# Two-layer graph attention on eight cores: the second layer's weights also loaded in transposed layout

## The diff under test

The host also lays out the second layer's weights transposed (`W_cols`, 512x512), and the sync engine loads them in four pieces of 256 KB straight to where the copies used to put them, behind the load of `a12`. The 16 transposes and the four copies are gone, and `weigh_w1` waits for the loads. The lists of all five engines are new; among other things the sync engine issues two tiles of x before the first block of the first layer's weights, where before that block went first. `streams` loses its entry for `turn_w1`.

```diff
-INPUTS = ("xT", "x", "adjT", "W_r", "a_rows", "W_rows", "a12_rows")
+INPUTS = ("xT", "x", "adjT", "W_r", "a_rows", "W_rows", "W_cols", "a12_rows")
...
 ORDER = {
     "tensor": (
-        "first0 project0*3 turn_w1*2 project0 turn_w1*2 turn_a project0*4 weigh_w1 project0 turn_top0 weigh_w1 "
-        "spread_top0 project0 weigh_w1 project0 weigh_w1 project0*2 sum0*2 project0 sum0*5 turn_top0 sum0 spread_top0 "
-        "sum0*22 split_x1 sum0*2 split_x1*2 project1 split_x1 project1 split_x1 project1*2 split_x1*2 project1*2 split_x1 "
...
+        "first0 project0*4 turn_a project0*5 turn_top0 weigh_w1 spread_top0 weigh_w1*3 project0*4 sum0*4 project0 sum0*3 "
+        "turn_top0 spread_top0 sum0*24 split_x1 sum0 split_x1*2 project1*2 split_x1 project1 split_x1*2 project1*2 "
+        "split_x1*2 project1*3 split_x1 turn_top1 split_x1 spread_top1 project1 rows1 split_x1*2 project1*2 split_x1*2 "
...
     "scalar": (
-        "load_w0 split_x*2 load_w0*3 split_x leaky load_adj split_x pick split_x load_adj leaky split_x leaky split_w1 "
-        "turn_w1*2 split_x*2 load_adj leaky*2 load_adj leaky*2 split_x*2 load_adj turn_w1*2 split_x leaky load_adj*2 "
-        "split_x load_adj split_x spread_top0 load_adj weigh0 leaky split_x leaky weigh0*2 split_x low_w1 weigh0 leaky*2 "
...
+        "split_x*2 load_w0*4 split_x*2 leaky*2 split_x load_adj leaky split_w1 split_x leaky load_adj split_x*2 load_adj "
+        "leaky split_x*2 leaky load_adj leaky split_x leaky load_adj split_x load_adj split_x spread_top0 weigh0 low_w1 "
+        "weigh0 load_adj leaky split_x load_adj leaky*2 weigh0*2 split_x load_adj split_x load_adj weigh0 leaky weigh0 "
...
     "vector": (
-        "load_w0 split_x*2 load_w0*3 split_x*4 score*2 split_w1 split_x mask split_x mask score*2 split_x mask split_x "
-        "mask score turn_a score split_x mask score*2 top0 mask split_x turn_top0 split_x spread_top0 mask weigh0 mask "
...
+        "split_x*2 load_w0*4 split_x*3 score*2 split_x score*2 split_x split_w1 mask split_x mask split_x*2 score mask "
+        "score split_x turn_a score*2 mask top0 split_x turn_top0 split_x spread_top0 mask weigh0 mask weigh0 split_x "
...
     "sync": (
-        "load_w0 load_xt*2 load_w0*3 load_xt*4 load_w1 load_xt*10 load_rows*4 store_x1*4 load_rows*4 store_x1*4 "
-        "load_rows*4 load_x1*8 store_x1*4 load_rows*4 store_x1*4 load_x1*8 load_residual*4 store1*2 load_residual*2 "
-        "store1*2 load_residual*2 store1*12 "),
+        "load_xt*2 load_w0*4 load_xt*4 load_w1 load_xt*10 load_rows*4 store_x1*3 load_rows store_x1 load_rows*3 "
+        "store_x1*3 load_rows*2 store_x1 load_rows*2 load_x1*5 store_x1*4 load_rows*2 load_x1 load_rows*2 load_x1*2 "
+        "store_x1*4 load_x1*8 load_residual*4 store1*4 load_residual*4 store1*12 "),
...
-        w1_turned = sem("w1_turned")
-        w1_t_ready = sem("w1_t_ready")
+        w1_t_loaded = sem("w1_t_loaded")
...
                     sp.dma_start(w1_raw[:, k, :], W_rows[k * P:(k + 1) * P, :]).then_inc(w1_loaded, 16)
                 sp.wait_ge(w0_ready, KC)
                 sp.dma_start(a12, a12_rows.rearrange("v h o -> v (h o)")).then_inc(a12_loaded, 16)
+                for q in range(KC):
+                    sp.dma_start(w1_t[:, q, :], W_cols[q * P:(q + 1) * P, :]).then_inc(w1_t_loaded, 16)
 
             def load_rows(b, k):
                 m = b * T + k
...
             def pick_heads(_, __):
                 act.wait_ge(pick_raw_ready, 3)
                 act.activation(pick[:, :, :], pick_raw, ACT.Copy).then_inc(pick_ready, 1)
-
-            def turn_w1(_, q):
-                act.wait_ge(w1_turned, q + 1)
-                act.activation(w1_t[:, q, :], ps_w[q % 2], ACT.Copy).then_inc(w1_t_ready, 1)
 
             def low_w1(_, __):
                 act.wait_ge(wa_done, KC)
...
                     mm = pe.transpose(ps_a[:, q, :], a12[:, q * P:(q + 1) * P], ident[0:2, 0:2])
                 mm.then_inc(a12_turned, 1)
 
-            def turn_w1(_, q):
-                pe.wait_ge(w1_loaded, 16 * KC)
-                if q >= 2:
-                    pe.wait_ge(w1_t_ready, q - 1)
-                for k in range(KC):
-                    mm = pe.transpose(ps_w[q % 2][:, k * P:(k + 1) * P], w1_raw[:, k, q * P:(q + 1) * P], ident[:, :])
-                mm.then_inc(w1_turned, 1)
-
             def weigh_w1(_, k):
                 if k == 0:
-                    pe.wait_ge(w1_t_ready, KC)
+                    pe.wait_ge(w1_t_loaded, 16 * KC)
                     pe.wait_ge(a_cols_ready, 1)
                 for q in range(KC):
                     mm = pe.matmul(ps_wa[:, k, :], w1_t[:, q, k * P:(k + 1) * P], a_cols[:, q, :, :].rearrange("p v h -> p (v h)"),
...
     T, KC = nodes // P, D // P
     shared = {"W_r": L0_gnn_W_r, "a_rows": np.broadcast_to(np.asarray(L0_gnn_a).reshape(1, -1), (P, L0_gnn_a.shape[0])),
               "W_rows": np.asarray(L1_gnn_W).transpose(1, 0, 2).reshape(D, -1),
+              "W_cols": np.asarray(L1_gnn_W).transpose(0, 2, 1).reshape(-1, D),
               "a12_rows": np.stack([np.asarray(L1_gnn_a1), np.asarray(L1_gnn_a2)])}
     shared = {name: np.ascontiguousarray(arr) for name, arr in shared.items()}
     maps = []
```

More of the change, by code:

```diff
@@ L22 @@
     "tensor": (
[15 rows of a table removed]
-    "scalar": (
-        "load_w0 split_x*2 load_w0*3 split_x leaky load_adj split_x pick split_x load_adj leaky split_x leaky split_w1 "
-        "turn_w1*2 split_x*2 load_adj leaky*2 load_adj leaky*2 split_x*2 load_adj turn_w1*2 split_x leaky load_adj*2 "
-        "split_x load_adj split_x spread_top0 load_adj weigh0 leaky split_x leaky weigh0*2 split_x low_w1 weigh0 leaky*2 "
[19 rows of a table removed]
-    "vector": (
-        "load_w0 split_x*2 load_w0*3 split_x*4 score*2 split_w1 split_x mask split_x mask score*2 split_x mask split_x "
-        "mask score turn_a score split_x mask score*2 top0 mask split_x turn_top0 split_x spread_top0 mask weigh0 mask "
[13 rows of a table removed]
-    "gpsimd": (
[9 rows of a table removed]
[13 rows of a table added]
+    "scalar": (
+        "split_x*2 load_w0*4 split_x*2 leaky*2 split_x load_adj leaky split_w1 split_x leaky load_adj split_x*2 load_adj "
+        "leaky split_x*2 leaky load_adj leaky split_x leaky load_adj split_x load_adj split_x spread_top0 weigh0 low_w1 "
+        "weigh0 load_adj leaky split_x load_adj leaky*2 weigh0*2 split_x load_adj split_x load_adj weigh0 leaky weigh0 "
[18 rows of a table added]
+    "vector": (
+        "split_x*2 load_w0*4 split_x*3 score*2 split_x score*2 split_x split_w1 mask split_x mask split_x*2 score mask "
+        "score split_x turn_a score*2 mask top0 split_x turn_top0 split_x spread_top0 mask weigh0 mask weigh0 split_x "
+        "mask split_x weigh0*2 mask low_w1 split_x mask weigh0*2 divide0 mask score*2 divide0*2 score mask score divide0 "
[11 rows of a table added]
+        "norm_last "),
+    "gpsimd": (
[8 rows of a table added]
     "sync": (
-        "load_w0 load_xt*2 load_w0*3 load_xt*4 load_w1 load_xt*10 load_rows*4 store_x1*4 load_rows*4 store_x1*4 "
-        "load_rows*4 load_x1*8 store_x1*4 load_rows*4 store_x1*4 load_x1*8 load_residual*4 store1*2 load_residual*2 "
-        "store1*2 load_residual*2 store1*12 "),
+        "load_xt*2 load_w0*4 load_xt*4 load_w1 load_xt*10 load_rows*4 store_x1*3 load_rows store_x1 load_rows*3 "
+        "store_x1*3 load_rows*2 store_x1 load_rows*2 load_x1*5 store_x1*4 load_rows*2 load_x1 load_rows*2 load_x1*2 "
+        "store_x1*4 load_x1*8 load_residual*4 store1*4 load_residual*4 store1*12 "),
 }
@@ L126, in streams @@
         "pick": [(0, 0)],
-        "turn_w1": [(0, k) for k in range(KC)],
         "spread_top0": batches,
@@ L170, in streams, with program @@
     }
-def program(nc, xT, x, adjT, W_r, a_rows, W_rows, a12_rows, out, x1_d):
+def program(nc, xT, x, adjT, W_r, a_rows, W_rows, W_cols, a12_rows, out, x1_d):
     B, N, D = x.shape
@@ L291, in program @@
         emin = [ps_four[:, i, :] for i in range(3)]
-        ps_w = [ps_y[:, i, :] for i in range(2)]
         ps_a = ps_ax[:, 0:2 * KC].rearrange("p (k v) -> p k v", k=KC)
@@ L863, in _ @@
             run("scalar", {"load_adj": load_adj, "load_w0": load_w0, "split_x": split_x, "leaky": leaky, "split_w1": split_w1, "pick": pick_heads,
-                 "turn_w1": turn_w1, "low_w1": low_w1, "spread_top0": weigh_start,
+                 "low_w1": low_w1, "spread_top0": weigh_start,
                  "weigh0": weigh0, "elu": elu, "norm0": norm0, "norm1": norm1, "split_x1": split_x1, "scores1": scores1,
@@ L1314, in sums1 @@
                 mm.then_inc(gated, 1)
-            run("tensor", {"first0": first0, "project0": project0, "turn_a": turn_a, "turn_w1": turn_w1, "weigh_w1": weigh_w1, "turn_top0": lambda b, _: turn_top(b), "turn_top1": lambda b, _: turn_top(B + b),
+            run("tensor", {"first0": first0, "project0": project0, "turn_a": turn_a, "weigh_w1": weigh_w1, "turn_top0": lambda b, _: turn_top(b), "turn_top1": lambda b, _: turn_top(B + b),
```

## What the kernel has to compute

```python
def layer0(h, adj, W_r, a):                   # h: 16 x 1024 x 512, adj: 16 x 1024 x 1024
    Wh_r = leaky_relu((h @ W_r).reshape(B, H, N, d), 0.2)          # H = 8, d = 64
    e = Wh_l @ a + swapaxes(Wh_r @ a, 2, 3)
    att = softmax(where(adj > 0, e, NEG), axis=-1)
    return elu((att @ Wh_r).reshape(B, N, H * d))

def layer1(x, adj, W, a1, a2):                # W: 8 x 512 x 64, a1, a2: 8 x 64
    h = einsum('bnf,hfo->bhno', x, W)
    s1, s2 = einsum('bhno,ho->bhn', h, a1), einsum('bhno,ho->bhn', h, a2)
    e = leaky_relu(s1[..., :, None] + s2[..., None, :], 0.2)
    attn = softmax(where(adj > 0, e, NEG), axis=-1)
    return concatenated_heads(einsum('bhnm,bhmo->bhno', attn, h))

x = layernorm(x + layer0(x, adj, ...))
x = layernorm(x + layer1(x, adj, ...))
```

## The kernel as it stood

| | before |
|---|---|
| time, median of 3 runs | 387.63 us (387.62 to 388.32) |
| profiled execution: time, span of the slowest core | 387.51 us, 385.8 us |
| spans of the 8 cores | 383.0 to 385.8 us |
| TensorE busy | 370.1 us (96%) |
| VectorE, ScalarE, GpSimd busy | 301.8, 260.9, 264.1 us |
| read from and written to HBM | 25.20 and 8.39 MB |

### Profiler output for the unedited kernel

One profiled execution on the slowest core, in us unless ns is written; L12 is line 12 of the kernel. 1 busy time (PEld: TensorE's weight loads), 2 busy tenths in 40 slices (PEclk: granted clock), 3 DMA queues, 4 the chain that ended last, 5 costly groups with the idle time before them and its releaser, 6 DMA issues.

```text
span 385.8 us, 7918 instructions; the slowest of 8 cores (383.0 to 385.8 us)
## 1 busy us (share of the span) xinstructions
PE 370.1 (96%) x2827; PEld 356.9 (93%) x2827; DVE 301.8 (78%) x580; ACT 260.9 (68%) x737; POOL 264.1 (68%) x270
## 2 busy tenths in 40 slices
PE   6999999999999999999999999999999999999980
PEld 5888889999998998999999999999999999999980
DVE  3266678888867662338799899999999999998984
ACT  4365244076462664675667789799998987978994
POOL 2425478496925265533359899998998999989672
PEclk9999999999999999999999999999999999999997
DMA  8948857604398516321000000000000410000005
GB/s 206 275 123 224 255 147 225 186 2 136 84 229 249 179 55 181 95 62 48 0 3 2 3 0 3 0 2 3 1 2 29 143 49 27 31 29 14 16 29 190
DMA packets 16315, 34.11 MB, mean 88 GB/s; under 512 B 1938, under 2 KB 1938, under 8 KB 16276
## 3 DMA queue, kind: packets, MB, share of 16 engines
q1 hardware_dynamic: 13972, 25.21, 22.8%
q10 hardware_dynamic: 2304, 8.39, 7.6%
HBM read 25.20 MB, written 8.39 MB: 87 GB/s over the span
## 4 chain that ended last, share of the span: by engine, by line
PE 74%; DVE 11%; DMA 6%; ACT 3%; POOL 2%; issue 2%; SPq 0%; ACTq 0%; DVEq 0%; POOLq 0%
PE ps_four L1311 14%; PE ps_pair L1287 13%; PE ps_y L1311 13%; PE ps_y L1214 8%; DVE gate L1038 6%; PE ps_four L1162 4%; PE ps_four L1164 3%; PE ps_four L1163 3%; PE ps_pair L1214 3%; DMA x_res<-x_scratch 2%; ACT x_res L736 2%; DVE stats L967 2%; PE ps_four L1270 2%; DMA x_res<-x 1%; DMA hh<-xT 1%
## 5 line engine op out<-in xcount | busy, mean ns | idle before, releaser
L1038 DVE SCALAR_TENSOR_TENSOR gate<-ps_four,fac,at 128x512 fp32r<-128x512 f32 x256 | 171.9, 740 | 8.7 <-PE ps_y L1311 7.9
L1287 PE MATMUL ps_pair<-xs,at 128*128 128x260 f32 x512 | 72.3, 283 | 0.0
L1311 PE MATMUL ps_four<-xs,gate 128*128 128x260 f32 x512 | 68.4, 283 | 0.3 <-DVE gate L1038 0.3
L1311 PE MATMUL ps_y<-xs,gate 128*128 128x260 f32 x496 | 67.3, 282 | 0.0
L1287 PEld LDWEIGHTS ps_pair<-xs,at 128*128 128x128 f32 x512 | 66.8, 188 | 0.4
L1311 PEld LDWEIGHTS ps_four<-xs,gate 128*128 128x128 f32 x512 | 64.5, 188 | 0.7 <-DVE gate L1038 0.5
L1311 PEld LDWEIGHTS ps_y<-xs,gate 128*128 128x128 f32 x496 | 63.7, 188 | 0.5
L823 ACT ACTIVATE ax<-ps_pair,fac 128x130 f32<-128x130 f32 x128 | 40.6, 375 | 15.7 <-PE ps_pair L1287 15.6
L624 POOL TENSOR_TENSOR xs<-xw,xs 128x1040 fp32r<-128x1040 f32 x16 | 36.0, 2247 | 19.8 <-ACT xs L808 19.8
L641 POOL TENSOR_TENSOR ev<-ev,ax 128x520 f32<-128x520 f32 (+1 forms) x32 | 37.9, 1185 | 7.2 <-ACT ax L823 3.1
L638 POOL TENSOR_TENSOR ev<-ev 128x520 f32<-128x520 f32 (+1 forms) x32 | 35.0, 1094 | 2.6 <-ACT ev L844 2.6
(11 more groups left out here) (168 smaller groups left out, 827.6 us busy)
## 6 DMA issues: line engine op xcount, KB each, us to landing
hh<-adjT ACTq DMA_DIRECT2D x16, 512.0 KB, 4.9
x_res<-x_scratch SPq DMA_DIRECT2D x24, 256.0 KB, 4.2
hh<-xT SPq DMA_DIRECT2D x16, 256.0 KB, 4.2
x_res<-x SPq DMA_DIRECT2D x16, 256.0 KB, 5.0
x_scratch<-x_res SPq DMA_DIRECT2D x16, 256.0 KB, 2.4
out<-x_res SPq DMA_DIRECT2D x16, 256.0 KB, 2.1
x_res<-W_r SPq DMA_DIRECT2D x4, 256.0 KB, 6.0
x_res<-W_rows SPq DMA_DIRECT2D x4, 256.0 KB, 5.3
```

The source lines that it names most:

```text
L1038: ins = dve.scalar_tensor_tensor(out=gate[m % 2][:, u, :], in0=ps_b[m % 2], scalar=fac[b][:, 0, u, h:h + 1], in1=at32[:, u, half * NH:(hal ...
L1287: mm = pe.matmul(ps_ax[:, 0:4 * C], at32[:, u, c * P:(c + 1) * P], xs[:, s:s + 2, u, 2:4, :].rearrange("p s a c -> p s (a c)"), start=(u = ...
L1311: mm = pe.matmul(gated_sum(M)[:, 0:4 * C], gate[m % 2][:, u, i * P:(i + 1) * P], xs[:, (b * H + h) % Q, u, :, :].rearrange("p a c -> p (a ...
```

## On the chip

Run time went up by 1.6%.

The change made the kernel slower: the ratio of its time to that of the kernel before is 1.0157, with a 95% interval of 1.0120 to 1.0193. The changed kernel took 392.72, 394.01 and 394.25 us, against a median of 387.6 us for the kernel before.

What follows compares the result with a forecast made beforehand. TensorE was taken as the bound, busy throughout 29.2 to 58.4 us. 387.6 less 1.85 for transposes plus 1.2 at the start gave 387.0 us; leaning to a 0.7 us start loss gave 386.5 us, range 385.2 to 388.2.

Steps and rivals of the forecast that it cites:

- the clock of TensorE: TensorE before layer 1: no clock term; removed work shortens the program nearly one for one.
- the later reordering: Engine lists after the start: their new order counted as nothing, 0 us.
- the start: First projection, from 5.62 to near 7.9 us: about 1.2 us lost, leaning to about 0.7 us.
- The prediction's own bad case: Start loses 2.3 us, an activation tile stops TensorE 0.5 us more: 388.6 us; slower by over 0.2%: chance 0.12.
- The exchange is worth 1.85 us, nearly one for one: TensorE before layer 1: two groups of eight transposes removed, 1.04 and 1.03 us, counted as 1.8 to 1.9 us.
- The transposed weights and the tiles come in time: Sync queue: 1 MB more, 5 us of transfer; weights wanted after nine more projections, activation tiles behind expected in time.

Runs made afterwards that it cites:

- the two halves of the lists joined: Changed kernel with the old lists for the start and from layer 1's first aggregation to the end, new lists between: 397.24 us, ratio 1.0265 (1.0247 to 1.0282).

## Afterwards

### Why the prediction was wrong

It forecast 386.5 us and a faster kernel; the changed kernel took 392.7 to 394.3 us, 1.57% more than the kernel before. The cause is the new order of the lists, not the exchange of transposes for loads: with the exchange kept and the order put back the kernel took 387.14 us, the time of the kernel before (ratio 1.000, 0.9984 to 1.0017). The new order without the exchange was not run. Three steps failed: the clock of TensorE was taken as unchanged and cost 2.55 us, the later reordering was counted as nothing and cost 3.2 us, and the start was put at 0.7 us and cost 2.4. The prediction's own bad case, 388.6 us, had the start nearly at its size and lacked the other two.

- **The exchange is worth 1.85 us, nearly one for one.** This held for the stretch of the change as made, but another loss covers it. From the projection of the third tile to the first layer-0 sum the kernel before takes 42.6 us; on the one core whose clock stayed up, with the new order and the first weight block back in front, it was 40.8 us. It does not hold for any order. With the old one, the extra megabyte in front of the activation tiles made TensorE wait 1.1 to 1.9 us at one go on three cores, and three cores fell to half clock. With the megabyte issued three tiles later both were gone and the ratio was 0.9983 (0.9964 to 1.0002), but TensorE then waited for VectorE's maximum, 1.6 us in all on one core, and for ScalarE's copies out of PSUM on others; 0.5 of the 1.9 us arrived in that stretch. That TensorE was busy in every window before did not mean that the engines feeding it had slack.
- **The transposed weights and the tiles come in time.** Right for the change as made: on none of the eight cores does TensorE stand idle between the third tile and the first layer-0 sum, and ScalarE waits for no tile to land from 20 to 36 us. Wrong for the old order, as just told.
- **The start loses about 0.7 us.** The mechanism was right: the first projection was named at 7.9 us, stood at 7.93 on the slowest core and at 7.6 on average. The size was not. The projection of the third tile starts 2.4 us later on average (16.9 against 14.5 us). With the first weight block put back in front of the two tiles alone, the kernel took 390.64 us, a ratio of 1.0070 in place of 1.0157, and the third tile started at 14.2 us. The prediction worked out 1.2 us and then leaned to less without a row for it; it had named the whole 2.3 us only as its bad case. Nothing between absorbed the slip: the first projection began 2.4 us later on average and the third tile's 2.4 us later, the filler transposes between them slipping with the rest.
- **The clock was not in the sum.** This step failed. The prediction priced TensorE's remaining work at its old durations. In the new list four groups of eight 128x16 matmuls follow each other, and in that row, or within 0.3 us behind it, the granted clock falls from 1.00 to 0.50 on all eight cores, for 5.1 us on average, which costs 2.55 us and outweighs the removed transposes: the stretch to the first layer-0 sum is 0.6 us longer instead of 1.9 us shorter. That the row can do this by itself is shown: made alone, in the kernel before, it put seven of eight cores at half clock and the time at 391.77 us, a ratio of 1.0122 (1.0103 to 1.0141), with waits of up to 0.6 us beside it on six of the seven and none on the other. Spread out again in the changed kernel, the fall disappears on seven of eight cores, though new waits of 1.8 us kept the time at 393.51 us. The Trainium skill, in "TensorE: Matmul & The Clock Gate", section "What's actually happening", describes two levels and a gate that follows how busy TensorE has been. The two levels are what this trace shows, 0.50 and 1.00. The profile has TensorE busy for 3.00 of 3.00 us while the clock falls, with matmul ends that are modelled, so the busy share of a profile did not tell which way the gate would go. Read with that share, the rule would have left the clock up and this stretch 1.9 us shorter; the measurement decides against such a reading.
- **The later reordering counts as nothing.** This failed by more than 3 us. In layer 1, from the first to the last gated sum, the changed kernel takes 194.3 us instead of 192.5. With the old order from there on, the part that can be compared took 180.8 us in place of 182.9. The trace shows where: 28 of the 64 adjacency sums follow the one before with a single gated sum between them, where 17 did, and they share one strip of PSUM that ScalarE must clear first. 20 of them begin 0.14 to 0.16 us behind the end of that clearing, where one did, and two or three do with the old order back. The times from the matmul ahead of each adjacency sum to its second matmul add up to 18.9 us, where they were 16.7, which is as large as the loss; no run moved these sums alone. At the end ScalarE has seven norms in a row, 4.93 us, after TensorE is done, and the stretch behind the last gated sum grew from 11.7 to 13.1 us. With two norms and the shift before them moved forward it was 11.5 us, though the time stayed at 393.23 us since the stretch before it grew.

The sum of the parts, from means over the eight cores: start 2.4, to the first layer-0 sum 0.6 (1.9 removed, 2.55 lost to the clock), from there to the first gated sum of layer 1 0.2, its aggregation 1.8, the end 1.4, together 6.4 us of span.

The order of arrival at the start agrees with the Trainium skill, "DMA: Bandwidth & Descriptors", section "Queues, rings and completion order", by which each DMA engine takes the descriptors of one ring in their order: as first transfer of the sync queue the weight block let ScalarE begin its split at 3.78 us, as third at 7.15 us.

### What to carry to other kernels

A change that comes with new instruction orders is two changes, and the order can be the larger one: run the exchange with the old order first. Removing work from an engine that is always busy pays only if the inputs behind it have slack, so look at the loads and at the engines that feed it at the moved time. Be wary of gathering small matmuls into one row between large ones, which cost 4.7 us when made alone here, and read the granted clock by windows and not as one mean: over the whole program it was 0.98 where it had been 0.99.

### What the runs showed of the hardware that was not expected

- The granted clock fell to half while the profile shows TensorE busy without a break: 3.00 of 3.00 us in the window of 45 to 48 us, clock 0.53. What ran just before were 128x16 matmuls, recorded with 0.26 us each and started about 0.10 us apart, eight in 0.96 us. The cores of one program differ in how long the fall lasts, 3.4 or 6.8 us. The row does not decide alone: in two runs with it one core of eight kept the full clock, and in a run without it, the old order with the loads, three cores fell for 3.4 us after waits of 0.7 to 1.9 us, while one that waited 2.0 us did not. Why one core falls and another doesn't stays open.
- A wait of TensorE can cost twice. With the two halves of the lists joined, a wait of 3.8 us for a split tile was followed on every core by 3.4 us at half clock, and one of 2.5 us by the same on seven of eight.
